# Router logits from x and from value rows times projected attention, ahead of the residual products

### Which function is being tuned?

```python
scale = 128 ** -0.5                       # x, ctx: (8, 128, 128); 4 heads of 32 channels
def att(q, k, v):                         # channel attention, for the global and the local weights
    scores = einsum('bhdn,bhen->bhde', q, k) * scale
    return einsum('bhde,bhen->bhdn', softmax(scores, -1), v)
q = layernorm(x); k = v = ctx
a = att(q*wqg + bqg, k*wkg + bkg, v*wvg + bvg) + att(q*wql + bql, k*wkl + bkl, v*wvl + bvl)
x1 = x + 2.0 * a * wp + bp
n = layernorm(x1)                         # eps 1e-5
probs = softmax(n @ router_w.T)           # 8 experts
gates = the two largest of probs, each on its expert
out = x1
for e in range(8):                        # 512 hidden channels
    h = gelu(n @ wg[e].T + wg_b[e]) * (n @ w1[e].T + w1_b[e])
    out += (h @ w2[e].T + w2_b[e]) * gates[:, e]
```

### Which lines change?

The logits are formed in PSUM from three parts: `bp` (as the column `bpc`) times `rwc`, the turned x (`x0T`) times `rwc`, and the turned value rows times `u`, the projected attention times `rwc`. A ninth column of `rwc` holds -1/128 and gives the negative mean of each row. The residual products come after the logits, the last of the four steps behind the placement product. The variance comes from squares summed by ScalarE in place of VectorE's statistics, and three of the eight blocks of rows are normalized by GpSimd. The clearing scatters go from the end of the tile loop to steps 12 and 15. The copies of the context with a column of ones go, and the sums over rows are products of their own. The choice of the two experts runs the same operations for each group, in another order. The rest of the diff declares buffers and semaphores, and packs `bp` as a tenth column.

```diff
+CLEAR_AT = (12, 15)
...
-        XCT = [ps[:, n, 0:2 * D].rearrange("p (b d) -> p b d", d=D) for n in (0, 1, 7, 0)]
+        XT = ps[:, 6, 0:2 * P].rearrange("p (b n) -> p b n", n=P)
+        UPS = [ps[:, 6 + g, 0:2 * GB * E1].rearrange("p (m b e) -> p m b e", m=2, b=GB) for g in range(GN)]
         RWSUM = ps[:, 7, 0:E]
-        LOGIT = [ps[:, 6, g * GB * E:(g + 1) * GB * E].rearrange("p (b e) -> p b e", e=E) for g in range(GN)]
-        PLACE = ps[:, 4, 0:(B + 1) * E].rearrange("p (b e) -> p b e", e=E)
+        LOGIT = [ps[:, 1 - g, 0:GB * E1].rearrange("p (b e) -> p b e", e=E1) for g in range(GN)]
+        PLACE = ps[:, 6, 0:(B + 1) * E].rearrange("p (b e) -> p b e", e=E)
...
+            pool.wait_ge(rwc_done, 2)
+            pool.wait_ge(rwcm_zero, 1)
+            for h in range(H):
+                hs = slice(h * HD, (h + 1) * HD)
+                pool.tensor_copy(rwcm[hs, h, :], rwc[hs, :]).then_inc(rwcm_done, 1)
+                pool.wait_ge(rwcm_done, h + 1)
...
+            for g in range(GN):
+                pool.wait_ge(nm_done, g + 1)
+                pool.tensor_scalar(part(nms, g), part(nm, g), float(D) ** -0.5, None, ALU.mult).then_inc(nms_done, 1)
+
+            for g in range(GN):
+                gs = slice(g * GB, (g + 1) * GB)
+                pool.wait_ge(sq_done, GB * (g + 1))
+                pool.tensor_tensor(part(var, g), part(sq_sum, g), part(eps_row, g), ALU.add).then_inc(var_done, 1)
+                inverse_root(GN + g)
+                pool.wait_ge(rstd_done, GN + g + 1)
+                pool.tensor_tensor(part(nmr, g), part(nm, g), part(rstd, g), ALU.mult).then_inc(nmr_done, 1)
+                pool.wait_ge(logit_sb, g + 1)
+                pool.tensor_tensor(part(prob, g), part(logit, g), part(rstd, g).unsqueeze(2).to_broadcast([P, GB, E]),
+                                   ALU.mult).then_inc(scaled, 1)
+                pool.wait_ge(nmr_done, GN + g + 1)
+                for b in ((3,), (6, 7))[g]:
+                    pool.wait_ge(x1_done, b // 2 + 1)
+                    pool.tensor_scalar(xn2[:, b, 0:D], x1[:, b, :], rstd[:, b:b + 1], nmr[:, b:b + 1], ALU.mult,
+                                       ALU.add).then_inc(xn2_pool, 1)
...
-                elif t + XG < T + LATE:
-                    clear(t + XG - T)
+                if t in CLEAR_AT:
+                    clear(CLEAR_AT.index(t))
...
+                if g == 0:
+                    sc.wait_ge(small_in, 16)
+                    sc.mul(bq_sum[:], col[:, 2:4], float(P)).then_inc(factors, 1)
                 context_sums(g)
-            sc.wait_ge(cT_in, 16)
-            for m in range(2):
+            sc.mul(wp2[:], col[:, 4:5], 2.0).then_inc(factors, 1)
+
+            def turned(i):
+                sc.wait_ge(x0T_ps, i + 1)
+                sc.copy(x0T[:, 2 * i:2 * i + 2, :], XT).then_inc(x0T_done, 1)
+
+            def values(m):
                 sc.activation(vT[:, m], cT, ACT.Identity, bias=col[:, 7 + m:8 + m],
                               scale=col[:, 5 + m:6 + m]).then_inc(vT_done, 1)
+
+            turned(0)
+            sc.mul(bpc[:], ones[:], col[:, 9:10]).then_inc(bpc_done, 1)
+            turned(1)
+            sc.wait_ge(cT_in, 16)
+            values(0)
+            turned(2)
+            turned(3)
             for g in range(GN):
                 sc.wait_ge(s_done, g + 1)
                 sc.activation(s[:, g], s[:, g], ACT.Exp, scale=SCALE).then_inc(exp_done, 1)
-            for g in range(GN):
+            values(1)
...
+            projected(0)
+            blocks(0, 2)
+            projected(1)
+            blocks(0, 3)
+            blocks(1, 2)
+            blocks(1, 3)
+
+            for i in range(4):
                 sc.wait_ge(att_ps, i + 1)
                 sc.copy(x1[:, 2 * i:2 * i + 2, :], ATT[i]).then_inc(x1_done, 1)
-
-            def transposed_residual(i):
-                sc.wait_ge(xcT_ps, i + 1)
-                sc.copy(xcT[:, 2 * i:2 * i + 2, :], XCT[i]).then_inc(xcT_sb, 1)
-
-            first_residual(0)
-            for i in range(1, 4):
-                first_residual(i)
-                transposed_residual(i - 1)
-            transposed_residual(3)
-            for g in range(GN):
+                sc.wait_ge(nms_done, i // 2 + 1)
+                for j in range(2):
+                    n = 2 * i + j
+                    sc.activation(waste[:, n, :], ATT[i][:, j, :], ACT.Square, bias=nms[:, n:n + 1], scale=float(D) ** -0.5,
+                                  accum_out=sq_sum[:, n:n + 1]).then_inc(sq_done, 1)
+
+            for g in range(GN):
+                gs = slice(g * GB, (g + 1) * GB)
                 sc.wait_ge(nmr_done, GN + g + 1)
-                for b in range(g * GB, (g + 1) * GB):
+                for b in ((0, 1, 2), (4, 5))[g]:
+                    sc.wait_ge(x1_done, b // 2 + 1)
                     sc.activation(xn2[:, b, 0:D], x1[:, b, :], ACT.Identity, bias=nmr[:, b:b + 1],
-                                  scale=rstd[:, b:b + 1]).then_inc(xn2_done, 1)
-            for g in range(GN):
-                gs = slice(g * GB, (g + 1) * GB)
+                                  scale=rstd[:, b:b + 1]).then_inc(xn2_act, 1)
...
-                gs = slice(g * GB, (g + 1) * GB)
-                v.wait_ge(c_in[g], 16)
-                v.tensor_copy(c33[:, gs, :, 0:HD], cn[:, gs, :].rearrange("p b (h j) -> p b h j", h=H)).then_inc(c33_done, 1)
...
-                for i in (2 * g, 2 * g + 1):
-                    v.wait_ge(x1_done, i + 1)
-                    for j in range(2):
-                        ins = v.bn_stats(stats[:, 2 * i + j, :], x1[:, 2 * i + j, :])
-                last[g] = mark(ins)
-                moments(g, -0.5)
-                variance(g)
-
             v.wait_ge(consts, N_CONST)
-            v.wait_ge(logit_ps, 4)
...
+            def largest(g):
+                v.wait_ge(logit_ps, g + 1)
+                then(g, v.tensor_reduce(part(lmax, g), LOGIT[g][:, :, 0:E], AX, ALU.max))
+
+            def below(g):
+                after(last[g])
+                v.tensor_tensor(part(logit, g), LOGIT[g][:, :, 0:E], wide(lmax, g), ALU.subtract).then_inc(logit_sb, 1)
+
+            def means(g):
+                v.tensor_copy(part(nm, g), LOGIT[g][:, :, E]).then_inc(nm_done, 1)
...
+            largest(0)
+            below(0)
+            means(0)
+            first_key(0)
+            key_max(0)
+            choice(0, 0)
+            without_first(0)
+            largest(1)
+            second_max(0)
+            below(1)
+            second_equal(0)
+            first_key(1)
+            second_key(0)
+            key_max(1)
+            key_max(0)
+            choice(1, 0)
+            choice(0, 1)
+            without_first(1)
+            both_choices(0)
+            second_max(1)
+            means(1)
+            second_equal(1)
+            second_key(1)
+            key_max(1)
+            choice(1, 1)
+            both_choices(1)
...
-                        mm = pe.matmul(G[g][hs, b, :], xn[:, n, hs], c33[:, n, h, :], start=True, stop=True)
+                        pe.matmul(G[g][hs, b, 0:HD], xn[:, n, hs], cn[:, n, hs], start=True, stop=True)
+                        mm = pe.matmul(G[g][hs, b, HD:HD + 1], xn[:, n, hs], ones[:, 0:1], start=True, stop=True)
...
+                if i >= 1:
+                    pe.wait_ge(x0T_done, i)
+                for b in range(2):
+                    mm = pe.transpose(XT[:, b, :], xs[:, 2 * i + b, :], ident[:])
+                mm.then_inc(x0T_ps, 1)
                 if i >= 2:
                     pe.wait_ge(bc_done, 2 * (i - 1))
                 pe.matmul(ATT[i], ones[:], bp[:].unsqueeze(1).to_broadcast([P, 2, D]), start=True, stop=False)
                 pe.matmul(ATT[i], ident[:], xs[:, 2 * i:2 * i + 2, :], start=False, stop=False)
-            warm(4, 6)
+            pe.wait_ge(x0T_done, 4)
+            warm(2, 6)
+
             pe.wait_ge(s_done, GN)
-            warm(6, 6)
-            pe.wait_ge(attn_done, GN)
-            warm(4, 6)
-            pe.wait_ge(vT_done, 2)
-            pe.wait_ge(rwc_done, 1)
+            pe.wait_ge(bpc_done, 1)
+            pe.wait_ge(rwc_done, 2)
+            for g in range(GN):
+                pe.matmul(LOGIT[g], bpc[:], rwc[:].unsqueeze(1).to_broadcast([D, GB, E1]), start=True, stop=False)
+                for j in range(GB):
+                    pe.matmul(LOGIT[g][:, j, :], x0T[:, g * GB + j, :], rwc[:], start=False, stop=False)
+            warm(3, 6)
+            pe.wait_ge(rwcm_done, H)
+
+            def project(g):
+                pe.wait_ge(attn_done, g + 1)
+                for m in range(2):
+                    for j in range(GB):
+                        for h in range(H):
+                            hs = slice(h * HD, (h + 1) * HD)
+                            mm = pe.matmul(UPS[g][hs, m, j, :], s[:, g, m, j, :], rwcm[:, h, :], start=True, stop=True)
+                mm.then_inc(u_ps, 1)
+
+            def logits(g):
+                pe.wait_ge(u_done, g + 1)
```

(175 more changed lines are left out.)

7 lines of the change are left out of this document (1 added, 6 removed).

### What did one profiled run look like?

The page is one execution under the profiler, slowest core; times in us unless marked ns, Lnnn a source line. Parts: engine busy times, 40 slices in busy tenths (PEclk is TensorE's granted clock), DMA queues, the critical chain, the costliest instruction groups (busy, mean ns, idle before and its releaser), DMA issues.

```text
span 110.9 us, 2701 instructions
## 1 busy us (share of the span) xinstructions
PE 102.0 (92%) x882; PEld 89.9 (81%) x882; DVE 92.2 (83%) x304; ACT 60.6 (55%) x165; POOL 63.5 (57%) x78
## 2 busy tenths in 40 slices
PE   6949998996979999999999999999999999999870
PEld 2427837972347999999999999999999999989760
DVE  5699995668999789999999999899999999779380
ACT  0529536488424866666666666666666666540811
POOL 7872200344018777877777777877877777730000
PEclk9999999999999999999999999999999999999998
DMA  2999999960500121111111221121113331110834
GB/s 71 275 363 420 416 420 418 417 268 5 201 6 25 53 50 52 31 49 52 49 49 55 49 47 50 56 46 38 39 49 53 53 49 47 47 55 29 269 129 142
DMA packets 6992, 13.84 MB, mean 125 GB/s; under 512 B 1137, under 2 KB 4338, under 8 KB 6978
## 3 DMA queue, kind: packets, MB, share of 16 engines
q1 hardware_dynamic: 4016, 9.50, 22.6%
q0 software_dynamic: 1440, 3.04, 11.0%
q10 hardware_dynamic: 1522, 1.12, 3.3%
HBM read 11.08 MB, written 2.59 MB: 123 GB/s over the span
## 4 chain that ended last, share of the span: by engine, by line
PE 64%; DVE 13%; DMA 11%; issue 4%; POOL 3%; ACT 2%; SPq 0%; ACTq 0%; POOLq 0%; DVEq 0%
PE ps L995 17%; PE ps L999 17%; PE ps L1012 15%; DMA cc<-results_dram 5%; DMA results_dram<-y,dst_i 4%; PE ps L921 4%; DMA xs<-x 3%; PE ps L982 2%; PE ps L974 2%; PE ps L870 2%; POOL results_dram L364 2%; PE ps L935 2%; PE ps L967 1%; DVE stats L565 1%; POOL rstd L333 1%
## 5 line engine op out<-in xcount | busy, mean ns | idle before, releaser
L472 ACT ACTIVATE act<-ps,ws 128x128 f32<-128x128 f32 x92 | 33.8, 368 | 23.1 <-PE ps L995 19.6
L819 DVE SCALAR_TENSOR_TENSOR hT<-ps,ws,act 128x128 f32<-128x128 f32 x92 | 31.7, 350 | 6.3 <-ACT act L472 0.9
L995 PE MATMUL ps<-xT,ws 128*128 128x128 f32 x184 | 35.7, 276 | 0.2 <-ACT xT L453 0.2
L999 PE MATMUL ps<-xT,ws 128*128 128x128 f32 x184 | 35.6, 275 | 0.0
L359 POOL DMA_INDIRECT xg<-tokens_dram,src_i x22 | 24.9, 1132 | 12.7 <-DVE src_i L748 6.3
L995 PEld LDWEIGHTS ps<-xT,ws 128*128 128x128 f32 x184 | 27.9, 192 | 0.7 <-issue 0.6
L364 POOL DMA_INDIRECT results_dram<-y,dst_i x21 | 24.7, 1175 | 6.4 <-issue 4.6
L999 PEld LDWEIGHTS ps<-xT,ws 128*128 128x128 f32 x184 | 27.9, 192 | 0.0
L1012 PE MATMUL ps<-ws,hT 128*128 128x128 f32 x184 | 24.4, 276 | 0.2 <-DVE y L778 0.2
L754 DVE COPY ws<-w_all 128x1672 f32 x22 | 22.7, 1037 | 0.0
L1012 PEld LDWEIGHTS ps<-ws,hT 128*128 128x128 f32 x184 | 22.4, 192 | 0.3 <-DVE y L778 0.3
(11 more groups left out here) (159 smaller groups left out, 109.3 us busy)
## 6 DMA issues: line engine op xcount, KB each, us to landing
w_all<-wpack SPq DMA_DIRECT2D x8, 836.0 KB, 13.2
tokens_dram<-xn SPq DMA_DIRECT2D x2, 272.0 KB, 2.2
cc<-ctxn SPq DMA_DIRECT2D x2, 256.0 KB, 5.4
cc<-ctxT SPq DMA_DIRECT2D x1, 512.0 KB, 6.3
cc<-results_dram SPq DMA_DIRECT2D x2, 256.0 KB, 4.6
cc<-results_dram ACTq DMA_DIRECT2D x2, 256.0 KB, 4.9
xg<-tokens_dram,src_i POOLq DMA_INDIRECT x22, 3.1
results_dram<-y,dst_i POOLq DMA_INDIRECT x21, 2.6
```

What stands on the lines that cost most here:

```text
L472: sc.activation(act[:, t % 2, c, :], gate_of(FC * t + c), ACT.Gelu, bias=ws[:, t % SLOTS, 2 * F + c:2 * F + c + 1]).then_inc(act_done, 1)
L819: v.scalar_tensor_tensor(out=hT[:, t % 2, c, :], in0=up_of(FC * t + c), scalar=ws[:, t % SLOTS, 2 * F + FC + c:2 * F + FC + c + 1], in1=ac ...
L995: pe.matmul(gate_of(k), ws[:, w, c * P:(c + 1) * P], xT[:, q, :], start=True, stop=True).then_inc(gate_ps, 1)
L999: pe.matmul(up_of(k), ws[:, w, F + c * P:F + (c + 1) * P], xT[:, q, :], start=True, stop=True).then_inc(up_ps, 1)
```

### What were the times without the change?

| what | before |
| --- | --- |
| median of 3 runs | 112.66 us (112.58 to 113.03) |
| the profiled execution's own time | 112.71 us |
| span of that execution | 110.9 us |
| mean granted TensorE clock | 0.996 |
| PE busy | 102.0 us (92%) |
| DVE busy | 92.2 us (83%) |
| POOL busy | 63.5 us (57%) |
| ACT busy | 60.6 us (55%) |
| chain that ended last: PE, DVE, DMA | 64%, 13%, 11% |
| power on POOL (L333), x4 | mean 1067 ns |
| filler products (L870), x57 | 15.2 us busy |

### What was predicted before the run?

One chain from projected attention to the first token tile was taken to set the time; 0.4 us kept at the gather and 0.25 us at the end gave 112.66 - 0.65 = 112.0 us, range 110.8 to 113.4 us.

### Faster or slower?

New time over old: 1.0594, so slower.

The changed kernel takes 119.48 us (median of 4 runs, 118.98 to 119.73) beside 112.68 us for the kernel before (4 runs): a ratio of 1.0594, 95% interval 1.0563 to 1.0625. It is 6.8 us slower. Some executions of a kernel here run at a lower granted clock and take longer; the times and ratios leave these out, among them two of the four of the kernel with 33-wide products.

The account below looks back on a forecast made before the run.

Parts of the forecast that it names:

- the one that carried the sum: Before the first tile: projection starts at 17.2 us, choice starts about 21 us instead of 24.34 us, ends near 25.2 us.
- the placement product: On PE, started at 27.21 us before: 2 us won, of which 0.5 us goes to the fillers behind it.
- Late token rows: Rows reach DRAM near 33.5 us, first gather was 32.78 us; 0.4 us of the 1.5 us kept at the gather.
- the way from the last square to the gather: ScalarE copies and squares end near 28.2 us; variance, power and normalizing put token rows in DRAM near 33.5 us.
- the earlier clearing: At the kernel's end: two clears ahead of the last scatter, moved to mid-loop, free about 0.25 us.
- The named way to a slower kernel: Squares with sums take 0.2 us more each, token rows land 1.6 us later, second tile waits: 113.9 us; slower 0.19.
- The 128 records of the projection: On PE before the value products: small-form records at 0.57/32 us, 2.3 us in all.
- the ten logit products of the x part: On PE ahead of the projection: two records each at 0.35/4 us, about 1.75 us.
- ScalarE's added copies: Four added copies on ScalarE hold the exponential back by about 0.5 us.
- the 0.2 us for each square: On ScalarE, in the slower case: each square with its sum takes 0.2 us more than a plain activation.

### Why was the prediction wrong?

The forecast was 112.0 us, a gain of 0.65 us. The kernel took 119.48 us.

**The main cause: TensorE ran out of instructions, and then ran at half clock.** The step that failed is the one that carried the sum: the projection starts at 17.2 us, takes 2.3 us, the first value products 1.4 us, so the choice of experts starts at 21 us and ends at 25.2 us. It took PE's stream as unbroken and at full clock. In the changed kernel PE stood still for 2.49 us from 20.25 us, in the middle of a group of equal products with nothing to wait for. Its next 16 KB block of instructions began to move only at 20.34 us, late behind the weights that filled all 16 DMA engines. With the last three of the eight weight transfers held back and PE's instructions unchanged, the block moved at 17.80 us, 0.31 us was left of the stop, and the kernel took 114.57 us (one run): 4.9 of the 6.8 us. With only 32 small products taken out ahead, by going back to 33-wide ones, it took 114.83 us; with 32 useless ones put in their place the stop was back, 2.63 us, and the time was 121.44 us (one run). Two things have to meet: transfers that delay the block, and a stream that uses up the last one meanwhile. The 64 projection products are 256 records of weight loads and products in 1.28 us, about as many as lie between two blocks.

The Trainium skill, Runtime: NRT & Kernel Launch, section Instruction fetch mechanics, says that the instruction memory is refilled in blocks of 16 KiB, 256 instructions, and that crossing a block costs little and is mostly hidden. The trace agrees with the size (9 transfers, 0.15 MB, one about every 250 records) and not with the rest here: 2.49 us were not hidden.

**The clock** was at half (1.2 GHz) from 23.34 to 30.17 us. It made 25 records of value products take 4.77 us, about 2.0 us more than at 0.11 us each, and the 24 residual records 4.26 us beside 2.85 us at full clock. Stop and clock together held PE up by 2.5 + 2.0 + 1.4 = 5.9 us, as an estimate. A run bears it out: with 33-wide products and with logit products of 126 columns in place of nine, there was no stop, the clock stayed at 1.0, and the projection started at 19.16 us, 1.07 us later than in the changed kernel, most of it for two wide opening products. In it the placement product came at 27.05 us, just behind the choice, and the second tile's transpose at 39.17 us:

```profile
36.27 1.25 POOL L399 DMA_INDIRECT xg<-tokens_dram,src_i  x1 [3.02 <-DMA tokens_dram<-xn]
...
39.17 0.33 PE L1091 MATMUL ps<-ident,xg 128*128 128x128 f32 x1 [1.53 <-DMA xg<-tokens_dram,src_i]
```

Less the 1.07 us that is 26.0 and 38.1 us, against 31.46 and 44.19 us in the changed kernel: 5.5 and 6.1 us. So without stop and clock the placement product would have come about 1.2 us earlier than the 27.21 us of the kernel before, where 2 us were forecast.

The stop alone does not explain the clock: with 33-wide products, nine columns and no stop it was still at half for 3.41 us. With 126 columns it stayed at 1.0, even with a stop of 1.22 us. So the thin products ahead of it brought it down; that the longer stop then doubled the stretch from 3.4 to 6.8 us fits, but no run had a stop of 2.5 us with wide products. The Trainium skill, TensorE: Matmul & The Clock Gate, Part 1, says that a hardware monitor sets the clock by how busy the array has been. These runs agree, with the addition that PE counted as 100% busy in the profile from 16 to 20 us, where it streamed mostly nine columns a product.

**Late token rows: the mechanism was right, the size too small.** The forecast put the token rows in DRAM at 33.5 us and kept 0.4 us of the gain at the gather. In the changed kernel the list of rows is ready at 36.74 us, but the first gather starts at 41.29 us, after the copies, squares, power and normalizing of the last step:

```profile
36.55 1.78 POOL L389 TENSOR_SCALAR xn<-x,rstd,nmr 128x128 f32<-128x128 f32 x2
36.56 0.18 DVE L838 TENSOR_SCALAR src_i<-row_i 128x23 int32<-128x23 int32 x1
...
41.29 1.25 POOL L396 DMA_INDIRECT xg<-tokens_dram,src_i  x1 [2.96 <-DMA tokens_dram<-xn]
...
44.19 0.33 PE L1082 MATMUL ps<-ident,xg 128*128 128x128 f32 x1 [1.71 <-DMA xg<-tokens_dram,src_i]
```

(the timeline of the changed kernel). PE waits 1.71 us for it, and the second tile's transpose runs at 44.19 us, 7.35 us later than the 36.84 us before, of which stop and clock explain 5.9 us. The kernel with wide logit products, without stop and at full clock, leaves nearly the same: 38.1 us, 1.3 us later than before, where the forecast had 0.4 us won. The term that was too small is the way from the last square to the gather: the forecast had 5.3 us (28.2 to 33.5 us), and it took 7.3 us in the changed kernel (33.95 to 41.29 us) and 6.7 us in the one with wide products (29.54 to 36.27 us). In the changed kernel GpSimd waits 2.96 us of it for the transfer of the rows to DRAM, and the last two blocks normalized on GpSimd take 0.89 us each. This share is read from the chains of waits; no run undid it alone.

**The end: not shown.** The forecast gave the earlier clearing 0.25 us, as the last scatter would no longer stand behind two clears. The end of the changed kernel is shorter than that of the kernel before. From the start of the last tile's result (y) to the end of the span it is 8.7 us (118.0 less 109.34) and was 9.8 us, and the results are read back 2.25 us after the last scatter, not 4.01 us (101.20 and 97.19 us):

```profile
105.17 0.96 POOL L401 DMA_INDIRECT results_dram<-y,dst_i  x1 [1.35 <-DVE y L868]
...
107.42 0.80 SPq L301 DMA_DIRECT2D cc<-results_dram  x2
```

But the kernel before with only its 33-wide products split into 32-wide and one-column ones and their copies taken out, its clears still at the end of the loop, has a short end too. It reads back 2.37 us after the last scatter, and from the last y to the end of its span it is 8.3 us:

```profile
97.13 0.97 POOL L363 DMA_INDIRECT results_dram<-y,dst_i  x1 [0.30 <-issue]
...
99.50 0.80 SPq L285 DMA_DIRECT2D cc<-results_dram  x2
```

So the 1.1 us cannot be put down to the clearing; what it gave stays open.

**The sum by the second tile and the end:** 5.9 us of stop and clock, 1.4 us of late token rows at the second tile, 0.9 us more by the last tile (not traced further), 1.1 us less at the end, not shown to be the change's: 7.1 us, the difference of the spans. The named way to a slower kernel, late token rows and 113.9 us, is near what is left once the stop is gone: 114.57 us with the weights held, part of which is still the clock.

**Smaller steps.** The 128 records of the projection took 1.28 us and not 2.3 us; the projection started at 18.09 us and not at 17.2 us; the ten logit products of the x part ahead of it took 2.15 us (15.20 to 17.35 us) where 1.75 us had been put. ScalarE's added copies did hold the exponential back by 0.5 us (14.37 us, before 13.86 us). A square takes 0.37 us and its read of the sum 0.20 us, but the next square starts 0.36 us after the first, beside the read: the 0.2 us for each square that the forecast kept for its slower way were not paid, though the token rows were late as it said.

### What carries over to other kernels?

Count a change in instructions too, not only in busy time: where hundreds of small products come in a microsecond or two while transfers fill all DMA engines, the engine's own instructions can come late. In a profile that is idle time put down to "issue", in the middle of a run of equal products, with an instruction transfer that starts inside it. Hold back transfers that are not needed soon, or cut the count ahead of the burst. And a record of a product that streams nine columns took about as long here as one of 128 (0.11 and 0.12 us at full clock) but the clock fell behind a run of them; wider ones kept it up.

### What did the runs show of the hardware that was not expected?

- A block of 16 KB of instructions for TensorE started 2.5 us later while weights moved at 398 to 425 GB/s than with the same instructions and the queue drained (20.34 and 17.80 us). In all four kernels with a stop PE went on 1.3 us after the block had landed, whether it had come to the stop at 20.25 or at 21.54 us.
- The place of the stop is a number of instructions: record 705 of TensorE in four kernels (stops of 2.49, 2.63, 1.22 and 0.31 us).
- TensorE's clock fell to half (at 22.71 us, for 3.41 us, in the kernel with 33-wide products) with no idle time shown ahead of it in the logit products of nine columns; with 126 columns in the same products it did not fall in any of four runs.
